# Delta rule: diagonal blocks of 14 inverted as two of 7 and a join, and the mask on M replaced by zeroing transfers and a copy on ScalarE

**Trace summary.** One profiled execution on the slowest core, in us unless ns is written; L12 is line 12 of the kernel. 1 busy time (PEld: TensorE's weight loads), 2 busy tenths in 40 slices (PEclk: granted clock), 3 DMA queues, 4 the chain that ended last, 5 costly groups with the idle time before them and its releaser, 6 DMA issues.

```text
span 1898.8 us, 40078 instructions
## 1 busy us (share of the span) xinstructions
PE 1828.3 (96%) x15048; PEld 1324.9 (70%) x15048; DVE 1196.1 (63%) x3307; ACT 712.7 (38%) x1883; POOL 705.9 (37%) x758
## 2 busy tenths in 40 slices
PE   7799999999889999999999999999999999999999
PEld 4467777777666666666445766666659979889698
DVE  6878788778646767767766666667665334234332
ACT  4233434343435555554001465655632212122221
POOL 4644544454215766665000267666634000000000
PEclk9899999999999999999999999999999999999999
DMA  6111111111103100100000001001040000000000
GB/s 188 29 23 21 32 17 29 21 25 16 23 13 125 37 26 26 37 26 20 1 1 1 10 20 29 20 20 30 11 178 1 1 11 1 10 1 1 10 1 10
DMA packets 94591, 52.22 MB, mean 28 GB/s; under 512 B 77256, under 2 KB 86336, under 8 KB 93632
## 3 DMA queue, kind: packets, MB, share of 16 engines
q1 hardware_dynamic: 94400, 49.65, 9.8%
HBM read 44.18 MB, written 5.45 MB: 26 GB/s over the span
## 4 chain that ended last, share of the span: by engine, by line
PE 75%; DVE 11%; issue 6%; POOL 4%; ACT 2%; SPq 1%; DMA 1%; DVEq 0%; ACTq 0%; POOLq 0%
PE ps L2536 18%; PE ps L1519 6%; PE ps L2408 5%; PE ps L1541 5%; PE ps L2067 5%; PE ps L1596 4%; PE ps L1557 4%; PE ps L1575 4%; PE ps L556 3%; PE ps L2614 3%; DVE big_b L914 3%; PE ps L686 2%; DVE big_a L507 2%; PE ps L1528 2%; PE ps L1662 2%
## 5 line engine op out<-in xcount | busy, mean ns | idle before, releaser
L1980 POOL TENSOR_TENSOR h_w<-h_w 125x336 int32<-125x336 int32 x384 | 336.3, 906 | 210.6 <-ACT h_w L1761 210.4
L1865 DVE CUSTOM_DVE_ANT_0 h_w<-ps,h_w 112x375 f32<-112x375 f32 x512 | 263.1, 543 | 0.5 <-PE ps L1519 0.2
L914 DVE SCALAR_TENSOR_TENSOR big_b<-ps,taps,big_b 128x444 f32<-128x444 f32 (+2 forms) x288 | 193.9, 673 | 67.7 <-ACT big_b L790 49.6
L1761 ACT ACTIVATE h_w<-ps 125x336 f32<-125x336 f32 x512 | 198.0, 468 | 21.6 <-PE ps L1541 21.6
L272 POOL TENSOR_TENSOR rstd<-var_eps,minus_half 112x4 f32<-112x4 f32 x12 | 12.2, 1018 | 406.5 <-DVE var_eps L259 406.5
L1541 PEld LDWEIGHTS ps<-h_w 32*125 32x125 f32 x3072 | 96.0, 183 | 62.0 <-issue 61.2
L1541 PE MATMUL ps<-h_w 32*125 32x112 f32 x3072 | 118.0, 282 | 7.7 <-DVE h_w L1865 5.0
L1874 DVE TENSOR_TENSOR h_w<-h_w,ps 128x112 f32<-128x112 f32 x128 | 34.7, 271 | 141.7 <-PE ps L1528 141.5
L1519 PE MATMUL ps<-h_w 32*112 32x375 f32 x1024 | 121.2, 519 | 0.8 <-DVE h_w L1865 0.8
L2067 PE MATMUL ps<-expert_w,big_a 128*112 128x512 f32 x256 | 113.6, 595 | 0.0
L556 PE MATMUL ps<-h_w,w 128*128 128x448 f32 x256 | 108.2, 545 | 4.7 <-ACT h_w L812 4.7
(11 more groups left out here) (357 smaller groups left out, 3848.4 us busy)
## 6 DMA issues: line engine op xcount, KB each, us to landing
h_w<-in_h SPq DMA_DIRECT2D x2, 4096.0 KB, 16.9
kq_w<-in_ctxT SPq DMA_DIRECT2D x16, 375.0 KB, 3.1
h_w<-in_ctxT SPq DMA_DIRECT2D x16, 375.0 KB, 3.2
h_w<-in_mask SPq DMA_DIRECT2D x16, 164.1 KB, 3.1
kq_w<-in_kq_w SPq DMA_DIRECT2D x8, 256.0 KB, 3.4
w<-in_vz_w SPq DMA_DIRECT2D x8, 256.0 KB, 3.5
blocks<-h_w SPq DMA_DIRECT2D x128, 12.2 KB
expert_w<-in_expert_w SPq DMA_DIRECT2D x1, 2048.0 KB
```

The costliest lines, as they stand in the source:

```text
L914: dve.scalar_tensor_tensor(p3(dst)[:, :, i:], p3(ps[:, bank, 0:GT])[:, :, 0:T - i], k.taps[:, h, n, TAPS - 1 - i:TAPS - i], p3(dst)[:, :, ...
L1761: act.activation(k.PTx[(4 * Q + r) % RING], ps[0:CK, turned_bank(Q, r), 0:NC * T], ACT.Exp).then_inc(s["exp"], 1)
L1865: dve.tensor_tensor_reduce(k.masked[r % 2], ps[0:T, score_bank(Q, r), 0:S2], k.mask_add[n % 2], -1.0, 3.0e38, ALU.add, ALU.min, k.neg_max[ ...
L1980: pool.tensor_tensor(P.bitcast(I32), P.bitcast(I32), k.mask_I[n % 2], ALU.mult).then_inc(s["weights"], 1)
```

**Starting point.**

- profiled execution: 1900.15 us, span 1898.8 us
- PE busy: 1828.3 us, 96%
- DVE busy: 1196.1 us, 63%
- ACT busy: 712.7 us, 38%
- POOL busy: 705.9 us, 37%
- granted TensorE clock: 0.994 of full speed
- chain that ended last: PE 75%, DVE 11%, issue 6%, POOL 4%, ACT 2%

**Computes.**

```python
def step(S, inp):                       # for every sequence and each of 8 heads of 128
    q_t, k_t, v_t, beta_t, alpha_t = inp
    S = S * alpha_t[..., None, None]
    kv = jnp.einsum('bhk,bhkv->bhv', k_t, S)
    S = S + jnp.einsum('bhk,bhv->bhkv', k_t, (v_t - kv) * beta_t[..., None])
    o_t = jnp.einsum('bhk,bhkv->bhv', q_t, S)
    return (S, o_t)
```

**Modification.**

- A 14x14 block is inverted as two 7x7 blocks by substitution (rows 1 to 6 for both at once), and the corner between them by two products of 7x7x7 elements, each with its reduction.
- Behind the gather of a head, 16 transfers write zeros over the diagonal 28x28 blocks of its N0 tiles. M then needs no mask: ScalarE copies it out of PSUM, between the gate's tanh and the copy of R. TensorE waits for the zeroing before it forms M.
- The steps are placed anew in VectorE's program: rows 1 to 6 in the unit four before, the two join parts in the unit three before, and the last step of the pair join at the start of the unit one before.

```diff
--- before.py
+++ after.py
@@ -492,28 +493,53 @@
     return k.kT[n], k.qT[n]
 
 
-def invert_row(dve, k, s, h, t):
-
-    first = (2 * (BLOCK - 1) + 1) * h + 2 * (t - 1)
+def halves_of(block):
+
+    return block.rearrange("p (e r) -> p e r", e=2)[:, :, 0:HALF * BLOCK].rearrange("p e (c m) -> p e c m", m=BLOCK)[:, :, :, 0:HALF]
+
+
+def invert_half_row(dve, k, s, h, t):
+
+    first = SMALL_DONE * h + (2 * t - 3 if t > 1 else 0)
+    N, inverse = halves_of(k.NI), halves_of(k.TI)
     if t == 1:
         dve.wait_ge(s["ni_in"], 32 * (h + 1))
         if h:
             dve.wait_ge(s["td_w"], 32 * h)
-    if first:
+            dve.wait_ge(s["tri"], first)
+        dve.tensor_copy(inverse[:, :, 0, 1], N[:, :, 0, 1]).then_inc(s["tri"], 1)
+    else:
         dve.wait_ge(s["tri"], first)
-    NI = k.NI.rearrange("p (m t) -> p t m", m=BLOCK)[:, t, 0:t]
-    TI = k.TI.rearrange("p (c m) -> p c m", c=BLOCK)
-    tmp = k.tri_tmp[:, 0:t * t].rearrange("p (c m) -> p c m", c=t)
-    dve.tensor_tensor(tmp, NI.unsqueeze(1).to_broadcast([128, t, t]), TI[:, 0:t, 0:t], ALU.mult).then_inc(s["tri"], 1)
+        tmp = k.tri_tmp[:, 0:2 * t * t].rearrange("p (e c m) -> p e c m", e=2, c=t)
+        dve.tensor_tensor(tmp, N[:, :, 0:t, t].unsqueeze(2).to_broadcast([128, 2, t, t]), inverse[:, :, 0:t, 0:t],
+                          ALU.mult).then_inc(s["tri"], 1)
+        dve.wait_ge(s["tri"], first + 1)
+        dve.tensor_reduce(inverse[:, :, 0:t, t], tmp, AXX, ALU.add).then_inc(s["tri"], 1)
+
+
+def join_halves(dve, k, s, h, part):
+
+    first = SMALL_DONE * h + 2 * HALF - 3 + 2 * part
+    N = k.NI[:, 0:BLOCK * BLOCK].rearrange("p (m t) -> p t m", m=BLOCK)
+    inverse = k.TI[:, 0:BLOCK * BLOCK].rearrange("p (c m) -> p c m", c=BLOCK)
+    shape = [128, HALF, HALF, HALF]
+    tmp = k.tri_tmp[:, 0:HALF ** 3].rearrange("p (c a b) -> p c a b", c=HALF, a=HALF)
+    between = k.tri_tmp[:, HALF ** 3:HALF ** 3 + HALF * HALF].rearrange("p (c a) -> p c a", c=HALF)
+    if part == 0:
+        rows, cols, to = inverse[:, 0:HALF, 0:HALF], N[:, HALF:, 0:HALF], between
+    else:
+        rows, cols, to = between, inverse[:, HALF:, HALF:].rearrange("p n t -> p t n"), inverse[:, 0:HALF, HALF:]
+    dve.wait_ge(s["tri"], first)
+    dve.tensor_tensor(tmp, rows.unsqueeze(2).to_broadcast(shape), cols.unsqueeze(1).to_broadcast(shape), ALU.mult).then_inc(s["tri"], 1)
     dve.wait_ge(s["tri"], first + 1)
-    dve.tensor_reduce(TI[:, 0:t, t], tmp, AXX, ALU.add).then_inc(s["tri"], 1)
+    dve.tensor_reduce(to, tmp, AXX, ALU.add).then_inc(s["tri"], 1)
 
 
 def rows_first(dve, k, s, h):
 
-    dve.wait_ge(s["tri"], (2 * (BLOCK - 1) + 1) * (h + 1) - 1)
+    dve.wait_ge(s["tri"], SMALL_DONE * (h + 1) - 1)
     dve.tensor_copy(k.TIn.rearrange("p (t c) -> p t c", t=BLOCK),
-                    k.TI.rearrange("p (c t) -> p t c", c=BLOCK)).then_inc(s["tri"], 1)
+                    k.TI[:, 0:BLOCK * BLOCK].rearrange("p (c t) -> p t c", c=BLOCK)).then_inc(s["tri"], 1)
 
 
 def join(eng, k, s, h, part):
@@ -620,7 +646,7 @@
         h, g = u // NG, u % NG
         M, R = k.M[u % 2], k.R[u % 2]
         if part == "M":
-            pe.wait_ge(s["N0"], u + 1)
+            pe.wait_ge(s[f"cleared{h % 2}"], 256 * (h // 2 + 1))
             pe.wait_ge(s[f"dn_in{h % 2}"], 192 * (h // 2 + 1))
             if is_late(u):
                 pe.wait_ge(s["QG"], UNITS)
@@ -812,7 +838,12 @@
             act.activation(k.W0[f % 2], ps[0:T, 3, 0:G * DK], ACT.Copy).then_inc(s["W0"], 1)
 
     def solve(u, part):
-        if part == "R":
+        if part == "M":
+            act.wait_ge(s["M_ps"], u + 1)
+            if u >= 2:
+                act.wait_ge(s["Y3"], u - 1)
+            act.activation(k.M[u % 2], four(ps[0:T, matrix_bank(u), 0:G * FAR]), ACT.Copy).then_inc(s["M"], 1)
+        elif part == "R":
             act.wait_ge(s["R_ps"], u + 1)
             if u >= 2:
                 act.wait_ge(s["O"], u - 1)
@@ -884,6 +916,7 @@
         values(u + 1, 6)
         squares(u)
         values(u + 1, 8)
+        solve(u + 1, "M")
         solve(u + 1, "R")
         values(u + 1, 13)
     for u in range(UNITS - AHEAD, UNITS):
@@ -1004,7 +1035,7 @@
             elif a == 2 and slot == 2:
                 start_dve_gate_out(dve, k, s, 1)
             elif a == NG + 1 and slot == 3:
-                rows(0, range(1, BLOCK))
+                rows(0, range(1, HALF + 2))
                 rows_first(dve, k, s, 0)
             elif a == NG + 3 and slot == 4:
                 for part in (1, 2, 3):
@@ -1018,12 +1049,13 @@
         if a == 2:
             dve.tensor_scalar(k.norm_w[:, :], k.norm_w[:, :], 0.5, None, ALU.mult).then_inc(s["setup_dve"], 1)
     values(0, 9)
-    solve(0, "M")
     for u in range(UNITS - AHEAD):
         a = u + AHEAD
-        h4, h3, h2 = head_due(u, 4), head_due(u, 3), head_due(u, 2)
+        h4, h3, h2, h1 = head_due(u, 4), head_due(u, 3), head_due(u, 2), head_due(u, 1)
+        if h1:
+            join(dve, k, s, h1, 3)
         if h3 is not None:
-            rows(h3, (10, 11))
+            rows(h3, (7,))
         keys(a, 2)
         if u:
             tail(u - 1, 3)
@@ -1033,30 +1065,27 @@
             tail(u - 1, 5)
         solve(u, "R")
         if h4 is not None:
-            rows(h4, (1, 2, 3, 4))
+            rows(h4, (1, 2, 3))
         if h3 is not None:
-            rows(h3, (12, 13))
+            rows(h3, (8,))
             rows_first(dve, k, s, h3)
         if h2 is not None:
             join(dve, k, s, h2, 1)
         keys(a, 4)
         values(u + 1, 7)
         if h4 is not None:
-            rows(h4, (5, 6))
+            rows(h4, (4,))
         values(u + 1, 9)
         keys(a, 10)
-        solve(u + 1, "M")
         if h4 is not None:
-            rows(h4, (7, 8, 9))
-        if h2 is not None:
-            join(dve, k, s, h2, 3)
+            rows(h4, (5, 6))
     for u in range(UNITS - AHEAD, UNITS):
         more = is_unit(u + 1)
         h4, h3, h2 = head_due(u, 4), head_due(u, 3), head_due(u, 2)
         if h4 is not None:
-            rows(h4, range(1, 6))
+            rows(h4, range(1, 4))
         if h3 is not None:
-            rows(h3, range(11, BLOCK))
+            rows(h3, range(7, HALF + 2))
             rows_first(dve, k, s, h3)
         if h2 is not None:
             join(dve, k, s, h2, 1)
@@ -1065,12 +1094,11 @@
         if more:
             values(u + 1, 7)
             values(u + 1, 9)
-            solve(u + 1, "M")
         else:
             cross_head_dve(dve, k, s, 0, 0)
         solve(u, "R")
         if h4 is not None:
-            rows(h4, range(6, 11))
+            rows(h4, range(4, 7))
         if h2 is not None:
             join(dve, k, s, h2, 3)
         tail(u - 1, 5)
@@ -1194,20 +1222,27 @@
 
         sp.wait_ge(s[f"nd_w{h % 2}"], 256 * (h // 2 + 1))
         if h:
-            sp.wait_ge(s["tri"], (2 * (BLOCK - 1) + 1) * h)
+            sp.wait_ge(s["tri"], SMALL_DONE * h)
             sp.wait_ge(s["pair"], 4 * h)
         for e, at in enumerate((FIRST, SECOND)):
-            sp.dma_start(square(half(k.NI, e)), pairs(k.nd[h % 2, :, :, at, at])).then_inc(s["ni_in"], 16)
+            sp.dma_start(square(half(k.NI[:, 0:BLOCK * BLOCK], e)), pairs(k.nd[h % 2, :, :, at, at])).then_inc(s["ni_in"], 16)
         for e in range(2):
             sp.dma_start(square(half(k.C_full, e)), pairs(k.nd[h % 2, :, :, FIRST, SECOND])).then_inc(s["c_in"], 16)
 
+    def clear(h):
+
+        for g in range(NG):
+            for p in range(PAIRS):
+                at = slice(p * PAIR, (p + 1) * PAIR)
+                sp.dma_start(p3(k.N0[(h * NG + g) % RINGS])[at, :, at], a["zeros"]).then_inc(s[f"cleared{h % 2}"], 16)
+
     def exchange(h):
 
 
-        sp.wait_ge(s["tri"], (2 * (BLOCK - 1) + 1) * (h + 1))
+        sp.wait_ge(s["tri"], SMALL_DONE * (h + 1))
         if h >= 2:
             sp.wait_ge(s[f"dn_in{h % 2}"], 192 * (h // 2))
-        for dram, tile in ((k.td, k.TI), (k.tn, k.TIn)):
+        for dram, tile in ((k.td, k.TI[:, 0:BLOCK * BLOCK]), (k.tn, k.TIn)):
             sp.dma_start(dram[h % 2].rearrange("e s p a b -> (e s p) (a b)"), tile).then_inc(s["td_w"], 16)
         sp.wait_ge(s["td_w"], 32 * (h + 1))
         if h:
@@ -1245,6 +1280,8 @@
             joined(0)
         h = head_due(u, 1) if u >= 0 else 0 if unit == NG + 3 else None
         if h is not None:
+            if h and not is_late(u):
+                joined(h)
             spread(h)
         if is_unit(unit):
             if unit % NG == 0 and 1 <= unit // NG < HEADS - 1:
@@ -1253,6 +1290,7 @@
             diagonal(unit)
             if unit % NG == NG - 1:
                 gather(unit // NG)
+                clear(unit // NG)
         f = u + 1
         if is_unit(f) and f % NG == 0 and 1 <= f // NG < HEADS - 1:
             sp.wait_ge(s["proj_vz"], 2 * f)
@@ -1261,7 +1299,7 @@
         if h is not None:
             exchange(h)
         h = head_due(u, 2) if u >= 0 else None
-        if h is not None:
+        if h is not None and is_late(u):
```

(26 more changed lines are left out.)

**After the run.** Faster: a run takes 0.55% less time than it did.

The changed kernel takes 1890.16 us, the median of four runs (1888.89 to 1892.37), against 1900.14 us for the median of four runs of the kernel before: a ratio of 0.9945, 95% interval 0.9923 to 0.9967. That is 10.0 us less. The profiled execution took 1892.37 us, with a span of 1891.1 us.

What follows compares the result with a forecast made beforehand. TensorE was taken to limit plain units and VectorE one unit per head; 9.6 us there, about 2 in the start-up and a few tenths in the last eight units sum to 12 us: 1888.5 us, range 1883 to 1895.

Steps and rivals of the forecast that it cites:

- the main term: Delta-rule stage, the busiest unit of each head: TensorE becomes the limit there as well, 6 units x 1.6 us = 9.6 us.
- That only the excess over TensorE's pace can be had: Unit with a head's substitution: 16.99 us against 15.26 in a plain unit; only the 1.73 us more can be had.
- That VectorE's work in that unit falls by over 2 us, inversion and mask together, enough to reach TensorE's pace: Busiest unit: inversion from some 6 us to about 4.1, mask of 0.50 us gone; over 2 us less, above the 1.73 excess.
- That ScalarE has room for the copy of M: ScalarE, just before its copy of R: it idles 1.81 us there, so a copy of M of 0.5 us fits.
- The named way to no gain: All 32 units: ScalarE's copy pushes R and Y1 by 0.5 us, 16 us against 12 saved, 1904 us; within 0.3% 0.09, slower 0.04.
- That the start-up gains about 2 us, as the inverse of head 0 is ready earlier: Start-up, where head 0 is inverted, VectorE is dense and M waits for the inverse: a gain of about 2 us.
- the time until M needs the zeros: Zeroing transfers of a head: they have about four units before M needs them.
- That the last eight units give back a few tenths: Last eight units of the delta-rule stage: they give back a few tenths of a us.

**Why the prediction was right, and where it was off.**

The change takes the blocks' inversion down from 13 rows to 6 rows and a join, moves M's mask off VectorE, and was forecast at 1888.5 us, 12 us below 1900.4. It came out at 1890.16 against 1900.14, 10.0 us less, within the range of 1883 to 1895. Step by step the trace gives 10.7 us in the busiest units (forecast 9.6), 0.3 us in the rest of the stage (a few tenths) and -1.8 us in the start-up (forecast +2): 9.2 us, beside the 10.0 between the medians. So the mechanism of the main term was right, the start-up was 3.8 us off with the wrong sign, and it is partly luck that 1.1 us more in the busiest units and the scatter of the runs hid some of that.

The main cause of the gain is the shorter inversion, in the one unit per head in which VectorE and not TensorE set the pace. In it the distance between two additions to R (the last step of each unit's solve) fell from 17.0 to 15.28 us, which is the distance in a unit without any inversion; so in five heads (in one of them apart from a dip of the clock before the change), while the first of the six fell from 17.63 to 15.49. With the new inversion alone, the mask left on VectorE and no zeroing, the distance was the same 15.28 us in the five and the kernel took 1886.68 us, ratio 0.993 (0.9917 to 0.9944) to the kernel before; with the mask and the zeroing changed alone it was 16.58 us and the kernel took 1899.25 us, ratio 0.9997 (0.9989 to 1.0006). The new placement of the steps was not run apart from the shorter inversion; the one step moved for its own sake, the last of the pair join, shows no gain: the units with that work took 15.89 us before and 15.88 after.

Point by point:

- *That only the excess over TensorE's pace can be had.* Right. VectorE lost 25.8 us of work, the time 10.0. The forecast for six units was 9.6 us; measured were 2.14 once and 1.71 five times, 10.7 us.
- *That VectorE's work in that unit falls by over 2 us, inversion and mask together, enough to reach TensorE's pace.* Right. In a traced unit the inversion's operations fell from 6.07 to 4.36 us (forecast: some 6 to about 4.1), and the mask of 0.49 us went: 2.2 us. A join was priced a little low: the two products of 343 elements took 0.76 us in this unit and 0.98 in the next, their reductions 0.51 us each, 2.8 us for both where 2.2 were estimated. VectorE then idled 0.35 us before the next keys. The gain was capped there: a mask of 0.50 us fewer on VectorE was worth 0.41 us a unit while VectorE was the limit, and nothing in five of the six units once the inversion was short.
- *That ScalarE has room for the copy of M.* Right. It waited 1.81 us before the copy of R, and afterwards 1.00 us, then copied M in 0.45, then waited 0.36 us more for TensorE. The named way to no gain, 0.5 us in all 32 units, didn't happen: a plain unit takes 15.27 us before and after.
- *That the start-up gains about 2 us, as the inverse of head 0 is ready earlier.* Wrong, and this step made the forecast too good. The inverse was ready 2.3 us earlier, but the first addition to R came 1.8 us later, at 106.93 us in place of 105.11. SyncE issues transfers in the order of its program, and the 16 that zero head 0's blocks stand between the transfers that bring in head 0's blocks and those that carry its inverse away, the exchange; each holds the queue for 0.81 to 0.96 us, 13.8 us together, so that the exchange left at 75.0 us with its data ready at 67.75. The same kernel with head 0's zeroing moved behind the exchange had it leave at 67.94 us, and the first addition at 101.97 us. (Its time, 1890.50 us, was no better, as twelve of the moved transfers then came too late for the second unit, which took 6.35 us longer.) The prediction had counted the time until M needs the zeros, about four units, and not what stands behind them in the queue: for head 0 that is the longest chain of the start-up.
- *That the last eight units give back a few tenths.* Right, 0.3 us from the last full unit's addition to the last of the stage.

With the zeroing left out and the mask back on VectorE the kernel took 3.5 us less than the changed one (1886.68 against 1890.16 us), and its last addition to R came 4.1 us earlier. So the second half of the change, seen alone and seen on top of the first, brought nothing: its gain in the busiest unit vanished under TensorE's pace but for 0.41 us in the first, and its transfers cost 4.8 us in the start-up (first addition at 106.93 against 102.15 us).

Idle time can have a second price. TensorE waited for head 0's chain, and ran at the lower of its two clocks afterwards. Rows of the changed kernel by stretch: length, busy time (and number of instructions) of PE, PEld, DVE, ACT and POOL, then the granted clock, the share of the DMA engines and GB/s.

```profile
70.00:82.00 12.00, 10.25 (x52) 6.78 (x51) 7.30 (x12) 1.81 (x3) 5.12 (x6) 0.86 0.20 41
82.00:94.00 12.00, 1.84 (x8) 1.57 (x8) 9.30 (x11) 1.07 (x2) 9.72 (x8) 0.60 0.28 46
94.00:104.00 10.00, 9.07 (x36) 6.29 (x36) 3.45 (x6) 2.54 (x5) 2.67 (x3) 0.62 0.37 33
```

But the longer wait adds little to that. M of unit 0 is formed at the low clock in every kernel here, whether TensorE had idled 11.88 us in one piece, as in the changed kernel, or 6.45 us, as with head 0's zeroing moved. The first matmuls after the wait (L620) and the eight of M, in this order, and last those of M in the second unit with the inversion alone, at full clock:

```profile
92.13 1.84 PE L620 MATMUL ps<-big_b 128*112 128x112 f32 x8 [11.88 <-DVE big_b L948]
...
96.03 1.76 PE L657 MATMUL ps<-expert_w,h_w 112*112 112x84 f32 x8 [0.26 <-DMA expert_w<-joined]
```

```profile
87.83 1.83 PE L620 MATMUL ps<-big_b 128*112 128x112 f32 x8 [6.45 <-DVE big_b L953]
...
91.72 1.76 PE L662 MATMUL ps<-expert_w,h_w 112*112 112x84 f32 x8 [0.25 <-DMA expert_w<-joined]
```

```profile
106.71 0.93 PE L658 MATMUL ps<-expert_w,h_w 112*112 112x84 f32 x8
```

From the start of M in unit 0 to the addition to R it is 106.93 - 96.03 = 10.90 us and 101.97 - 91.72 = 10.25 us: the clock accounts for some 0.65 us of the start-up's delay, the place in the queue for the rest.

The low clock cost more in a unit that had run without a wait before. The stretch behind the wait for the zeros, in the second unit of the kernel whose zeroing was moved:

```profile
110.00:118.00 8.00, 8.00 (x34) 6.17 (x35) 1.98 (x4) 3.58 (x9) 0.00 (x0) 0.60 0.14 18
```

The Trainium skill, "TensorE: Matmul & The Clock Gate", section "Part 1: The HAM clock gate", says that the gate knows two rates, 2.4 and 1.2 GHz, and drops to the lower one when the engine was idle. The trace agrees: a mean of 0.60 to 0.62 is mostly 1.2 GHz, after 11.88 us of idleness in one kernel, and after a wait of 3.21 us in the other. There the unit took 6.35 us longer for a wait of 3.21. The rest is of the size that the low clock would cost: by estimate, 8 us at 0.60 of full speed fall 3.2 us short. So a wait in a stretch that ran at full clock can cost more than its length.

**What to carry to other kernels.**

Before adding transfers that have plenty of time until their own data is needed, look at what is issued behind them on the same queue; the start-up, where nothing runs ahead yet, is where it hurts. Work taken off an engine is worth only its excess over the next limit, stage by stage, so two savings aimed at the same unit don't add: price the second one after the first. And when a wait is moved, follow the unit that now waits, as it may give back more than was won.

**What the runs showed of the hardware.**

Three things were not expected.

The zeroing transfers hold the queue about twice as long as copies of the same size. Both move 28 x 4 rows of 112 bytes, 12.2 KB, between SBUF and HBM, but a zeroing one takes 0.81 us in SyncE's queue at the median of 128, while four of the block copies take 1.62 us. So a transfer of 112 rows takes its queue 0.4 to 0.8 us, and 16 of the slow ones decided the start-up. The direction alone isn't the reason, nor the number of rows: the transfers that spread the inverses from HBM into Dn write 14 x 16 rows of 56 bytes in SBUF and hold the queue for 0.41 us (median of 64). What makes the copy of the packed constant slow was not tried.

The granted clock dips now and then in work in which TensorE is busy for 89 to 97% of the time. In the kernel before there is one dip behind the start-up, in the changed one there are two, both behind the delta rule, in work that the change didn't touch:

```profile
360.00:380.00 20.00, 18.77 (x112) 13.12 (x111) 17.53 (x44) 6.79 (x21) 7.17 (x9) 0.91 0.02 4
```

```profile
880.00:900.00 20.00, 19.30 (x131) 11.27 (x124) 14.21 (x44) 3.57 (x9) 3.89 (x4) 0.92 0.00 1
1380.00:1400.00 20.00, 17.72 (x192) 10.86 (x185) 8.58 (x25) 7.94 (x18) 8.38 (x9) 0.91 0.23 81
```

The dip at 360 to 380 us cost its unit 18.56 - 16.99 = 1.57 us. Two such are 3.1 us, and the changed kernel's execution lost 3.05 us behind the stage. So a comparison of two single profiles can be off by one or two times 1.6 us, and the distances between marks inside a unit are the steadier measure. Behind the stage, without a dip there, the kernel before took 1331.1 us and the one with the mask and the zeroing alone 1331.0, the changed one with its two dips 1334.2. What sets off a dip stays open. The one in the kernel before began right after TensorE had waited 1.23 us for VectorE, and its next eight matmuls took 3.57 us in place of 1.98; but the same wait stands in five other units of that trace without a dip.

Small steps on VectorE are not priced by their size. The product of 8 elements of the new inversion took 0.17 us in the start-up and 0.86 in the traced busiest unit. There it ended at 293.94 us, 0.03 us after an operation of GpSimd (292.98 + 0.93), and steps of 0.6 to 0.8 us in the kernel before end with one of GpSimd in the same way (61.98 + 0.62 against 61.65 + 0.94 us). So VectorE seems to have waited for GpSimd inside the operation, where the profile shows it as busy; no run tested that.
